# A cross-attention layer on one core: scores between single projections of keys, and the fourth maximum ahead of the third shift

## The chip, the cores and the metric

The kernel runs on one core of a Trainium2 chip. The metric is the device time of one execution in microseconds (us); lower is better. Before the change the median of three runs is 474.09 us (473.77 to 475.57).

## The reference

For 16 batches, x is 100 x 512 and the context is 361 x 512. The layer has 16 heads of 32 columns. All the arithmetic is float32.

```python
a = layer_norm(ctx, ln_gamma, ln_beta)              # over the 512 columns, eps 1e-5
Q = x @ Wq.T;  K = a @ Wk.T;  V = a @ Wv.T          # each split into 16 heads of 32
scores = einsum('bhtd,bhsd->bhts', Q, K) * 32 ** -0.5
scores = where(mask, scores, -inf)
attn = softmax(scores, axis=-1)
out = einsum('bhts,bhsd->bhtd', attn, V) @ Wo.T
return x + tanh(gate) * out
```

## The kernel before

Each engine runs a program written out by hand, in order, and engines meet through semaphores. A product that needs float32 accuracy is done by three matmuls (lines 374 to 377): each operand is split into a high and a low part, and high x high, high x low and low x high are added in PSUM. The high parts are made on ScalarE (ACT), the low parts on VectorE (DVE).

All queries are projected first. Then comes a loop over the batches b = 0 to 13. In step b the kernel does the attention of batch b and, between its pieces, projects keys and values of batch n = b + 1. Each step works on four groups g of four heads. For one group:

- TensorE (PE): `scores(b, g)` (L488) writes 3 chunks of keys x 4 heads x 100 queries into the four banks of ps_s. There is one such set of banks, so it waits until ScalarE has read the group before (`s_kept`).
- ScalarE: `keep_scores(b, g)` (L739) copies the three chunks to `probs` with mask and scale, in three instructions (L745). Later `exponentials(b, g)` (L750, L752) takes exp of the whole group; it waits for the shift of the group.
- VectorE: `column_maximum(b, g)` (L1099) takes the maximum over the three chunks with two instructions (L1101, L1105). `shift(b, g)` (L1108, L1110) subtracts the maximum of all keys. `add_chunks(b, g)` (L1114) adds the three chunks of exponentials (L1118, L1121) for the sums of the softmax.
- GpSimd (POOL): one PARTITION_ALL_REDUCE a group (L921) turns the column maximum into the maximum over all keys, on every partition. It has two buffers and starts after `column_maximum`; `shift` waits for it.

Beside these, a step holds on TensorE `k_projection(n, 0..3)` (L441, twelve matmuls each), `v_projection(n, 0..2)` (L465, twelve each), `probability_sums(b - 1)` (L527), from b = 4 on `out_projection(b - 4)` (L578), and last `values(b, 0..3)` (L505), which wait for the exponentials. `k_projection(n, g)` writes one of two banks and waits until `keep_k` has read it. `out_projection` shares a bank with the keys, so it waits for `keep_k(n, 2)`. The next step's `scores(n, 0)` waits for `keep_k(n, 3)`.

VectorE holds besides `keep_k(n, g)` (L1091, L1095: projected keys out of PSUM), `keep_nT_lo(b + 2, half)` (L1085, L1088: the low part of the next but one context), `invert_sums` (L1124) and `scale_attn` (L1130, L1136; it waits for the inverted sums, which go through DRAM by SyncE's queue), and `finish_out`. ScalarE holds `keep_v`, `keep_nT_hi`, `keep_attn`, and in steps 0 to 10 the statistics of a later context (`key_means`, `key_variances`).

Two kinds of step hold more. Steps 0, 3, 6, 9 and 11 carry `norm_guess` before `shift(b, 0)` and `norm_finish` before `keep_k(n, 0)` on VectorE (small instructions for the layer norm of two or three batches) and a small transpose on TensorE; they are called norm steps below. Steps 4, 8 and 12 carry `split_attn_hi` on ScalarE and `split_attn_lo` on VectorE (L1144), four instructions each; they are called split steps.

The last two batches (b = 14 and 15) have an order of their own, written out after the loop (L651 on TensorE, L875 on ScalarE, L1254 on VectorE). There, one `k_projection` stands between two `scores`.

Of the kernel before, what the change touches and what calls it, by code (L numbers as in the profile page):

```python
# [28 lines left out]
def xattn_program(nc, xT, ctx, ctxT, maskT_in, wqT, wkT, wvT, woT, gamma, beta, gate, outT):  # L29
# [26 lines left out]
    with ExitStack() as stack:  # L56
# [316 lines left out]
        def _(pe):  # L373
# [67 lines left out]
            def k_projection(b, g):  # L441
                if b == 0:

                    if g == 0:
                        pe.wait_ge(w_lo, DC)
                    elif g == G - 1:
                        pe.wait_ge(centred, 2 * DC)
                elif g == 0:

                    pe.wait_ge(k_kept, G * b - 1)  # L450
                    if b >= QB + 2:
                        pe.wait_ge(out_ready, b - QB - 1)
                elif g == 1:
                    pe.wait_ge(k_kept, G * b)
                else:
                    pe.wait_ge(k_kept, G * b + g - 1)
                for k in range(DC):
                    if g == 0:
                        pe.wait_ge(nT_lo, DC * b + k + 1)
                    last = split_product(k_bank(b, g)[:, 0:S_EVEN],  # L460
                                         wkh[:, k, g * P:(g + 1) * P], wkl[:, k, g * P:(g + 1) * P],
                                         nT_h[b % 2][:, k], nT_l[b % 2][:, k], k == 0, k == DC - 1)
                last.then_inc(k_in_psum, 1)
# [24 lines left out]
            def scores(b, g):  # L488


                if b >= 1 or g >= 1:
                    pe.wait_ge(s_kept, SC * (G * b + g))
                if b == LAST:
                    pe.wait_ge(k_kept, G * b + g + 1)
                elif g == 0:
                    pe.wait_ge(k_kept, G * b + G)
                for c in range(SC):
                    for j in range(HG):
                        at = slice(HEAD_DIM * j, HEAD_DIM * (j + 1))
                        last = nc.tensor.matmul(ps_s[0:rows[c], j, c * T:(c + 1) * T],  # L500
                                                kT[at, b % 2, g, c * P:c * P + rows[c]],
                                                q_sb[at, g, b * T:(b + 1) * T], start=True, stop=True)
                last.then_inc(s_in_psum, 1)
# [113 lines left out]
            for b in range(LAST - 1):  # L617
                n = b + 1
                scores(b, 0)
                if b >= 1:  # L620

                    probability_sums(b - 1)
                v_projection(n, 0)
                scores(b, 1)
                k_projection(n, 0)
                k_projection(n, 1)
                scores(b, 2)
                v_projection(n, 1)
                scores(b, 3)
                k_projection(n, 2)  # L630
                k_projection(n, 3)
                for i, (_, _, at) in enumerate(NORM_GROUPS):
                    if i >= 1 and at == b - 1:

                        if b >= 1:
                            pe.wait_ge(attn_kept, b)
                        else:
                            pe.wait_ge(std_kept, 1)
                        std_transpose(i, ps_av)
                v_projection(n, 2)  # L640
                if b >= QB:
                    if b == QB:
                        pe.wait_ge(wo_lo, DC)
                    out_projection(b - QB)
                if b == LAST - 2:
                    scores(LAST - 1, 0)
                for g in range(G):
                    values(b, g)


            b = LAST - 1  # L651
# [28 lines left out]
        def _(act):  # L680
# [40 lines left out]
            def keep_nT_hi(b, half):  # L721
                act.wait_ge(cT_in[half], 16 * b + 16)
                if half == 0:
                    if b == 1:
                        act.wait_ge(xT_used, DC * QN)
                    else:

                        act.wait_ge(v_in_psum, SC * (b - 1))
                at = slice(half * DC // 2, (half + 1) * DC // 2)
                nc.scalar.copy(nT_h[b % 2][:, at, 0:S], cT[:, at]).then_inc(nT_hi, DC // 2)  # L730

            def keep_v(b, c):
                if c == 0:
                    act.wait_ge(rstd_ready, group_of(b) + 1)
                act.wait_ge(v_in_psum, SC * b + c + 1)
                nc.scalar.activation(v_sb[0:rows[c], b % 2, c], v_bank(b, c)[0:rows[c]], ACT.Identity,  # L736
                                     scale=key_all[0:rows[c], b, 1, c:c + 1]).then_inc(v_kept, 1)

            def keep_scores(b, g):  # L739
                if g == 0 and b >= 1 and b != LAST - 1:  # L740

                    act.wait_ge(av_done, b if b < LAST else LAST - 1)
                act.wait_ge(s_in_psum, G * b + g + 1)
                for c in range(SC):
                    nc.scalar.activation(probs_of(b)[:, g, c].rearrange("p (j t) -> p j t", j=HG),  # L745
                                         ps_s[:, :, c * T:(c + 1) * T], ACT.Identity,
                                         bias=key_all[:, b, 0, c:c + 1],
                                         scale=key_all[:, b, 1, c:c + 1]).then_inc(s_kept, 1)

            def exponentials(b, g):  # L750
                act.wait_ge(shifted, G * b + g + 1)
                nc.scalar.activation(probs_of(b)[:, g], probs_of(b)[:, g], ACT.Exp, scale=scale).then_inc(probs_ready, 1)  # L752
# [92 lines left out]
            for b in range(LAST - 1):  # L845
                n = b + 1
                keep_scores(b, 0)
                if b >= 1:
                    keep_attn(b - 1)
                keep_nT_hi(b + 2, 0)  # L850
                keep_v(n, 0)
                keep_scores(b, 1)
                exponentials(b, 0)
                keep_nT_hi(b + 2, 1)
                keep_scores(b, 2)
                exponentials(b, 1)
                keep_v(n, 1)
                keep_scores(b, 3)
                if b % QB == 0 and b >= QB:
                    for g in range(G):  # L860
                        split_attn_hi(b // QB - 1, g)
                exponentials(b, 2)
                for i, (_, _, at) in enumerate(NORM_GROUPS):
                    if i >= 1 and at == b - 1:
                        keep_std(i, ps_av)
                for s in range(B):
                    if STATS_STEP[s] == b:
                        key_means(s)
                exponentials(b, 3)
                keep_v(n, 2)  # L870
                for s in range(B):
                    if STATS_STEP[s] == b:
                        key_variances(s)

            b = LAST - 1  # L875
# [50 lines left out]
        def _(dve):  # L926
# [290 lines left out]
            for b in range(LAST - 1):  # L1217
                n = b + 1
                column_maximum(b, 0)
                if b >= 1:  # L1220
                    invert_sums(b - 1)
                for i, (_, _, at) in enumerate(NORM_GROUPS):
                    if i >= 1 and at == b - 1:
                        norm_guess(i)
                shift(b, 0)
                keep_nT_lo(b + 2, 0)
                column_maximum(b, 1)
                for i, (_, _, at) in enumerate(NORM_GROUPS):
                    if i >= 1 and at == b - 1:
                        norm_finish(i)  # L1230
                keep_k(n, 0)
                keep_k(n, 1)
                shift(b, 1)
                if b >= 1:
                    scale_attn(b - 1)
                column_maximum(b, 2)
                add_chunks(b, 0)
                shift(b, 2)
                if b % QB == 0 and b >= QB:
                    for g in range(G):  # L1240
                        split_attn_lo(b // QB - 1, g)
                column_maximum(b, 3)
                keep_k(n, 2)
                add_chunks(b, 1)
                shift(b, 3)
                keep_k(n, 3)
                add_chunks(b, 2)
                keep_nT_lo(b + 2, 1)
                if b < LAST - 2:
                    add_chunks(b, 3)  # L1250
                if b >= QB:
                    finish_out(b - QB)

            b = LAST - 1  # L1254
# [76 lines left out]
```

## Time and profile before

| | |
|---|---|
| median of three runs | 474.09 us |
| the profiled execution | 474.25 us, its span 472.5 us |
| TensorE matmul (PE) busy | 462.0 us, 98% |
| VectorE (DVE) busy | 392.1 us, 83% |
| ScalarE (ACT) busy | 333.3 us, 71% |
| GpSimd (POOL) busy | 100.9 us, 21% |
| loop over b = 0 to 13, first scores to the first scores of b = 14 | 62.27 to 418.24 us |

A line of the trace gives the engine, the line of the kernel, the operation, what it writes and reads, how often, and in brackets how long the engine was idle before it and which work ended that. PE is matmuls, PEld the load of weights ahead of them. L500 is the matmul of `scores`, L520 of `values`, L533 of `probability_sums`, L375 to L377 of every projection.

### The profile page before, as it was taken

What the parts mean: (1) busy time and instruction counts of PE and PEld (TensorE: products, weight loads), DVE (VectorE), ACT (ScalarE), POOL (GpSimd) and SP (SyncE); (2) the same over time, 40 slices, a digit from 0 to 9 for tenths busy, and PEclk for the clock granted to TensorE, in tenths of its full rate; (3) what the DMA queues carried; (4) which work ended last, traced back from release to release, by engine and by line L of the source; (5) the groups of instructions that cost most, each with busy time, mean ns of one, the idle gap of its engine ahead of it and who ended that gap; (6) DMA issues with size and microseconds to landing.
All of it is one profiled execution on the core that took longest, in us unless ns stands there. A gap on an engine that the chain in (4) does not pass through costs nothing.

```text
span 472.5 us, 13031 instructions
## 1 busy us (share of the span) xinstructions
PE 462.0 (98%) x5487; PEld 396.6 (84%) x5487; DVE 392.1 (83%) x652; ACT 333.3 (71%) x573; POOL 100.9 (21%) x71
## 2 busy tenths in 40 slices
PE   9999999999999899999999999999999999999997
PEld 8989888787878688888888887888888888888876
DVE  6487999787889879798978788997989898889882
ACT  4463677878786877878787887678775775758750
POOL 0000013131222122221312221222222122225700
PEclk9999999999999899999999999999999999999999
DMA  8977431423232150414142330504030224201101
GB/s 254 314 230 247 126 128 34 114 66 101 67 100 68 38 162 1 148 52 140 46 133 83 102 100 13 171 18 136 1 113 24 75 66 120 56 20 41 37 3 69
DMA packets 31906, 45.12 MB, mean 95 GB/s; under 512 B 5768, under 2 KB 24024, under 8 KB 31848
## 3 DMA queue, kind: packets, MB, share of 16 engines
q1 hardware_dynamic: 31848, 44.29, 30.4%
q8 instruction: 43, 0.70, 0.6%
q14 instruction: 15, 0.12, 0.1%
HBM read 40.24 MB, written 4.02 MB: 94 GB/s over the span
## 4 chain that ended last, share of the span: by engine, by line
DVE 38%; PE 37%; ACT 7%; issue 7%; POOL 7%; DMA 3%; SPq 0%; POOLq 0%; DVEq 0%; ACTq 0%
DVE probs L1110 10%; PE ps_w L375 8%; PE ps_w L376 7%; PE ps_w L377 7%; POOL maxima L921 7%; DVE maxima L1101 5%; DVE maxima L1105 5%; PE ps_s L500 3%; DVE prob_sums L1118 3%; DVE kT L1095 3%; ACT ctx_sb L774 2%; DVE prob_sums L1121 2%; PE ps_s L375 2%; ACT probs L745 2%; PE ps_av L520 2%
## 5 line engine op out<-in xcount | busy, mean ns | idle before, releaser
L921 POOL PARTITION_ALL_REDUCE maxima<-maxima x64 | 99.7, 1558 | 327.6 <-DVE maxima L1105 327.6
L745 ACT ACTIVATE probs<-ps_s,key_all 128x400 f32<-128x400 f32 x180 | 110.0, 681 | 23.1 <-PE ps_s L500 21.4
L752 ACT ACTIVATE probs<-probs 128x1200 f32<-128x1200 f32 x60 | 72.5, 1208 | 56.8 <-DVE probs L1110 56.4
L1110 DVE TENSOR_TENSOR probs<-probs,maxima 128x1200 f32<-128x1200 f32 x60 | 84.3, 1405 | 19.2 <-POOL maxima L921 19.2
L500 PEld LDWEIGHTS ps_s<-q_sb,kT 32*128 32x128 f32 (+1 forms) x1536 | 46.7, 181 | 17.7 <-issue 17.0
L500 PE MATMUL ps_s<-q_sb,kT 32*128 32x100 f32 (+1 forms) x1536 | 57.5, 279 | 0.0
L1101 DVE TENSOR_TENSOR maxima<-probs 128x400 f32<-128x400 f32 x60 | 34.7, 578 | 17.3 <-ACT probs L745 17.3
L375 PE MATMUL ps_w<-wqh,wkh 128*128 128x362 f32 x128 | 43.2, 337 | 0.0
L377 PE MATMUL ps_w<-wqh,wkl 128*128 128x362 f32 x128 | 42.5, 332 | 0.0
L376 PE MATMUL ps_w<-wql,wkh 128*128 128x362 f32 x128 | 42.0, 328 | 0.0
L1121 DVE TENSOR_TENSOR prob_sums<-prob_sums,probs 128x400 f32<-128x400 f32 x56 | 40.2, 717 | 1.9
L736 ACT ACTIVATE v_all<-ps_w,key_all 128x512 f32<-128x512 f32 (+1 forms) x47 | 31.8, 677 | 12.9 <-PE ps_w L377 12.9
L1105 DVE TENSOR_TENSOR maxima<-maxima,probs 128x400 f32<-128x400 f32 x60 | 34.5, 575 | 7.0 <-DVE maxima L1101 0.9
L1118 DVE TENSOR_TENSOR prob_sums<-probs 128x400 f32<-128x400 f32 x56 | 40.0, 715 | 0.0
L375 PE MATMUL ps_w<-wvh,nTh 128*128 128x512 f32 (+1 forms) x96 | 39.4, 410 | 0.0
L375 PE MATMUL ps_w<-nTh,wkh 128*128 128x362 f32 x112 | 38.3, 342 | 0.0
L520 PE MATMUL ps_av<-probs,v_all 128*32 128x100 f32 (+1 forms) x1344 | 34.1, 253 | 4.2 <-ACT probs L752 4.1
L376 PE MATMUL ps_w<-wvl,nTh 128*128 128x512 f32 (+1 forms) x96 | 38.0, 396 | 0.0
L375 PE MATMUL ps_w<-wvh,wqh 128*128 128x512 f32 (+1 forms) x92 | 37.8, 411 | 0.1
L377 PE MATMUL ps_w<-wvh,nTl 128*128 128x512 f32 (+1 forms) x96 | 37.8, 393 | 0.0
L520 PEld LDWEIGHTS ps_av<-probs,v_all 128*32 128x32 f32 (+1 forms) x1344 | 29.1, 110 | 9.9 <-ACT probs L752 6.2
L376 PE MATMUL ps_w<-nTl,wkh 128*128 128x362 f32 x112 | 36.8, 329 | 0.0
(174 smaller groups left out, 974.3 us busy)
## 6 DMA issues: line engine op xcount, KB each, us to landing
cT<-in_ctxT SPq DMA_DIRECT2D x32, 361.0 KB, 3.8
ctx_sb<-in_ctx SPq DMA_DIRECT2D x16, 512.0 KB, 3.9
ctx_sb<-in_ctx SPq DMA_DIRECT2D x16, 210.0 KB, 4.3
std_bc<-std_scratch SPq DMA_DIRECT2D x16, 180.5 KB, 3.3
recip_bc<-recip_scratch SPq DMA_DIRECT2D x56, 50.0 KB, 1.9
v_all<-in_xT SPq DMA_DIRECT2D x3, 800.0 KB, 6.8
x_all<-in_xT SPq DMA_DIRECT2D x12, 200.0 KB, 3.5
out_columns_dram<-x_all SPq DMA_DIRECT2D x12, 200.0 KB, 4.4
```

Of the source, the lines that this page charges most:

```text
L375: nc.tensor.matmul(dst, wh, mh, start=start, stop=False)
L376: nc.tensor.matmul(dst, wh, ml, start=False, stop=False)
L377: return nc.tensor.matmul(dst, wl, mh, start=False, stop=stop)
L500: last = nc.tensor.matmul(ps_s[0:rows[c], j, c * T:(c + 1) * T], kT[at, b % 2, g, c * P:c * P + rows[c]], q_sb[at, g, b * T:(b + 1) * T], ...
L520: last = nc.tensor.matmul(ps_av[at, g * T:(g + 1) * T], v_sb[0:rows[c], b % 2, c, h * HEAD_DIM:(h + 1) * HEAD_DIM], probs_of(b)[0:rows[c], ...
L745: nc.scalar.activation(probs_of(b)[:, g, c].rearrange("p (j t) -> p j t", j=HG), ps_s[:, :, c * T:(c + 1) * T], ACT.Identity, bias=key_all ...
L752: nc.scalar.activation(probs_of(b)[:, g], probs_of(b)[:, g], ACT.Exp, scale=scale).then_inc(probs_ready, 1)
L921: nc.gpsimd.partition_all_reduce(rowmax[:, g % 2], colmax[:, g % 2], P, bass.bass_isa.ReduceOp.max).then_inc(rowmax_ready, 1)
L1101: nc.vector.tensor_tensor(colmax[:, g % 2], probs_of(b)[:, g, 0], probs_of(b)[:, g, 1], ALU.max).then_inc(max_partial, 1)
L1105: nc.vector.tensor_tensor(colmax[:, g % 2], colmax[:, g % 2], probs_of(b)[:, g, 2], ALU.max).then_inc(colmax_ready, 1)
L1110: nc.vector.tensor_tensor(probs_of(b)[:, g], probs_of(b)[:, g], rowmax[:, g % 2:g % 2 + 1].to_broadcast([P, SC, GT]), ALU.subtract).then_i ...
L1118: nc.vector.tensor_tensor(prob_sums[:, g], probs[:, g, 0], probs[:, g, 1], ALU.add).then_inc(partly_added, 1)
```

## The change

Only the order of calls inside the loop over b changes, on three engines. No call is added or removed, nothing changes in their bodies, and SyncE's and GpSimd's programs stay as they are.

```diff
 # TensorE
                 scores(b, 1)
                 k_projection(n, 0)
+                scores(b, 2)
                 k_projection(n, 1)
-                scores(b, 2)
+                scores(b, 3)
                 v_projection(n, 1)
-                scores(b, 3)
                 k_projection(n, 2)
                 k_projection(n, 3)
 # ScalarE
                 keep_scores(b, 1)
                 exponentials(b, 0)
-                keep_nT_hi(b + 2, 1)
                 keep_scores(b, 2)
                 exponentials(b, 1)
+                keep_scores(b, 3)
+                keep_nT_hi(b + 2, 1)
                 keep_v(n, 1)
-                keep_scores(b, 3)
                 # here, in split steps: split_attn_hi x 4, then exponentials(b, 2)
 # VectorE
                 # column_maximum(b, 0), invert_sums(b - 1), in norm steps norm_guess
+                keep_nT_lo(b + 2, 0)
                 shift(b, 0)
-                keep_nT_lo(b + 2, 0)
                 column_maximum(b, 1)
                 # here, in norm steps: norm_finish
                 keep_k(n, 0)
+                shift(b, 1)
+                column_maximum(b, 2)
                 keep_k(n, 1)
-                shift(b, 1)
                 if b >= 1:
                     scale_attn(b - 1)
-                column_maximum(b, 2)
+                column_maximum(b, 3)
+                shift(b, 2)
                 add_chunks(b, 0)
-                shift(b, 2)
                 if b % QB == 0 and b >= QB:
                     for g in range(G):
                         split_attn_lo(b // QB - 1, g)
-                column_maximum(b, 3)
+                shift(b, 3)
                 keep_k(n, 2)
                 add_chunks(b, 1)
-                shift(b, 3)
+                add_chunks(b, 2)
                 keep_k(n, 3)
-                add_chunks(b, 2)
                 keep_nT_lo(b + 2, 1)
                 if b < LAST - 2:
                     add_chunks(b, 3)
```

## Rows read from the trace of the kernel before

**Rows 1.** The page, part 1: busy time, share of span, instructions of each engine.
```profile
PE 462.0 (98%) x5487; PEld 396.6 (84%) x5487; DVE 392.1 (83%) x652; ACT 333.3 (71%) x573; POOL 100.9 (21%) x71
```

**Rows 2.** Waits of weight loads, 62 to 424 us: total us, times, longest.
```profile
PEld ps_av L520 <- ACT probs L752: 6.2, 9, 2.4
...
PEld ps_av L533 <- DVE prob_sums L1121: 2.9, 8, 0.8
```

**Rows 3.** Timeline of PE, scores: start us, length us, engine, line, operation.
```profile
62.27 0.89 PE L500 MATMUL ps_s<-q_sb,kT 32*128 32x100 f32 x24
...
239.95 0.89 PE L500 MATMUL ps_s<-q_sb,kT 32*128 32x100 f32 x24
...
265.53 0.89 PE L500 MATMUL ps_s<-q_sb,kT 32*128 32x100 f32 x24
...
270.12 0.89 PE L500 MATMUL ps_s<-q_sb,kT 32*128 32x100 f32 x24
...
275.10 0.89 PE L500 MATMUL ps_s<-q_sb,kT 32*128 32x100 f32 x24
...
278.86 0.89 PE L500 MATMUL ps_s<-q_sb,kT 32*128 32x100 f32 x24
...
418.24 0.89 PE L500 MATMUL ps_s<-q_sb,kT 32*128 32x100 f32 x24
...
428.89 0.89 PE L500 MATMUL ps_s<-q_sb,kT 32*128 32x100 f32 x24
...
431.88 0.89 PE L500 MATMUL ps_s<-q_sb,kT 32*128 32x100 f32 x24
```

**Rows 4.** End of step 3: timeline of PE, then a stretch with its granted clock.
```profile
160.28 1.23 PE L520 MATMUL ps_av<-probs,v_all 128*32 128x100 f32 x24 [2.18 <-ACT probs L752]
...
161.40:162.90 1.50, 1.50 (x28) 1.30 (x24) 1.06 (x3) 1.50 (x6) 0.00 (x0) 0.50 0.00 0
```

**Rows 5.** Timelines of ACT, DVE and POOL in step 8.
```profile
271.08 1.84 ACT L745 ACTIVATE probs<-ps_s,key_all 128x400 f32<-128x400 f32 x3
272.80 1.21 ACT L752 ACTIVATE probs<-probs 128x1200 f32<-128x1200 f32 x1
...
270.89 1.41 DVE L1110 TENSOR_TENSOR probs<-probs,maxima 128x1200 f32<-128x1200 f32 x1 [1.11 <-POOL maxima L921]
272.22 0.91 DVE L1088 TENSOR_TENSOR nTl<-cT,nTh 128x722 fp32r<-128x722 f32 x1
...
273.71 0.57 DVE L1105 TENSOR_TENSOR maxima<-maxima,probs 128x400 f32<-128x400 f32 x1
...
276.08 1.41 DVE L1110 TENSOR_TENSOR probs<-probs,maxima 128x1200 f32<-128x1200 f32 x1 [0.28 <-POOL maxima L921]
...
274.58 1.47 POOL L921 PARTITION_ALL_REDUCE maxima<-maxima  x1 [3.72 <-DVE maxima L1105]
```

**Rows 6.** Timeline of DVE in norm step 6.
```profile
218.52 0.57 DVE L966 TENSOR_SCALAR var_eps<-mean_var 128x9 f32<-128x9 f32 x1
...
220.43 1.40 DVE L1110 TENSOR_TENSOR probs<-probs,maxima 128x1200 f32<-128x1200 f32 x1
```

**Rows 7.** Timelines of POOL and DVE where both are at work.
```profile
259.35 1.47 POOL L921 PARTITION_ALL_REDUCE maxima<-maxima  x1 [2.90 <-DVE maxima L1105]
...
259.47 1.16 DVE L1118 TENSOR_TENSOR prob_sums<-probs 128x400 f32<-128x400 f32 x1
...
439.12 2.35 POOL L921 PARTITION_ALL_REDUCE maxima<-maxima  x1 [0.78 <-DVE maxima L1105]
...
440.06 1.22 DVE L1136 TENSOR_TENSOR attn_all<-attn_all,recip_bc 128x400 f32<-128x400 f32 x1
```

**Rows 8.** Step 8: two pieces of the chain of waits, then the weight load of out_projection.
```profile
282.55 2.18 DVE attn_split L1144 x4
...
285.90 0.50 DVE kT L1095
...
286.52 0.19 PEld L375 LDWEIGHTS ps_w<-attn_split,woh 128*128 128x128 f32 x1 [0.29 <-issue]
```

## The prediction, as put on record before the change was run

> **What bounds the kernel now.** I read the busy shares first: TensorE is busy 98% of the span [rows 1], so a reorder can give back only what TensorE loses, and any new wait on TensorE is paid in full. Next I read who makes it wait: `values` waits for exponentials (6.2 us in 9 places) and `probability_sums` for the added chunks (2.9 us in 8) [rows 2]. The chain of waits runs over VectorE for long stretches, but only its end (fourth exponential, last sum) touches TensorE.
>
> How much is lost, by the starts of the steps' first scores [rows 3]: the loop takes 418.24 - 62.27 = 355.97 us. Step 7 shows no wait on TensorE and takes 265.53 - 239.95 = 25.58. Without its output projection (twelve matmuls; I take 2.28, about a fifth less than the 2.94 of a v_projection, which is what 3.76 between the third and fourth scores leaves after 0.82 of scores) a clean step is 23.3. The transpose in a norm step adds about 0.1; step 0 has no sums and is about 0.8 shorter; step 13 ends its stretch before its `values` (2.2). So clean: 22.6 + 3 x 23.3 + 0.1 + 9 x 25.58 + 0.3 + 23.4 = 346.5. Lost: 9.5 us. The largest piece is the end of step 3: 2.18 us idle, after which the granted clock is 0.50 (1.2 GHz, the lower level) for some 1.5 us [rows 4].
>
> **The change part by part.** All instructions stay, so only waits change. I write times as t, from the first scores of a step, and use step 8 (t = 0 at 265.53).
>
> *TensorE.* The number of switches between scores and projections stays. Old: second scores at t 4.59, then 4.98 with two k_projections, then 3.76 with a v_projection, fourth scores at 13.33 [rows 3]. New: one k_projection between scores, which the tail shows at 431.88 - 428.89 = 2.99. So third scores at 7.58, fourth at 10.57, output projection at 286.52 - 265.53 = 20.99 as before [rows 8].
>
> *ScalarE under these.* A copy of scores takes 1.84 (1.72 until the next instruction), an exponential 1.09 to the next [rows 5]; 2.81 a group against 2.99. The copy of group 1 runs t 5.55 to 7.39, in time for 7.58. Group 0's exponential then ends at 8.36, and the copy of group 2 (its scores done at 8.5) at 10.4, in time for 10.57 by less than 0.2 us. So in an ordinary step the third and fourth scores cost nothing, or up to 0.3 each step; I take 0.05 for nine steps: **0.4** (0 to 2.7).
>
> *keep_nT_lo ahead of shift 0.* It takes 0.82 of VectorE and falls into the 1.11 idle before that shift [rows 5], so in ordinary steps it is free. In norm steps there is no such hole: norm_guess fills it, 218.52 to 220.43 [rows 6]. There shift 0 moves to t 4.18 + 1.91 + 0.82 = 6.91, ends at 8.32; exponential 0, which now stands ahead of the copy of group 2, ends at 9.46; the copy at 11.30; the fourth scores start at about 11.4 instead of 10.57. Old, two projections hid this. Price 0.85 x 5 steps (0.7 in step 0): **4.1** (0.6 to 1.2 each, 3.0 to 6.0).
>
> *Maxima and shifts.* From the start of a column maximum's second instruction to the shift it is 276.08 - 273.71 = 2.37 [rows 5]. New: that instruction at t 7.54 for group 1, shift 1 at 9.91 to 11.3; group 2's at 11.89, GpSimd from 12.76. keep_k 1, then scale_attn at 12.9, inside GpSimd's time. What that costs rows 7 show: an addition begun 0.12 after GpSimd took 1.16 where 0.57 is usual, and scale_attn 1.22. So scale_attn ends at 14.0, the fourth maximum is issued by 15.1 (scores 3 are copied by 14.3: exponential 1 waits for shift 1 and holds that copy), shift 2 runs to 16.5. GpSimd's fourth reduction falls on shift 2, waits for it (2.35 instead of 1.47, [rows 7]) and ends near 17.9; the addition after shift 2 pays 0.65 in turn and add_chunks 0 ends at 18.2. Shift 3 then ends at 19.5, the fourth exponential (behind statistics) at about 21.0. `values` of group 3 is due at 22.8 in the shortest step. So the 9.5 us of old waits go.
>
> *Split steps.* Their four splits (2.18) stand between add_chunks 0 and shift 3: 18.2 + 2.18 + 1.32 + 0.50 puts keep_k 2 at 22.3. Old, keep_k 2 began at 285.90 and the output projection's weights loaded at 286.52, hardly late [rows 8]; now two instructions of add_chunks and shift 3 stand ahead of it, while shift 2 begins only 0.5 earlier than before (15.1 for 15.6). The output projection is due at 20.99: 1.3 late, x 3: **3.9** (0.35 without the delays by GpSimd, to 1.6; 1.0 to 4.8).
>
> *Norm steps' ends.* norm_finish (about as long as the guess) delays keep_k 0, which now stands ahead of shift 1. By the same chain keep_k 2 ends at 22.2, where TensorE, itself 0.95 late, wants it at 21.95: 0.25 x 3 in steps 6, 9, 11. Step 3 has no output projection as cushion: keep_k 3 and the last sums are 0.4 and 0.45 late; step 0's last sums 0.3. Together **1.9** (0 to 3.5).
>
> Queues: SyncE's work is released at most earlier; scale_attn waits at t 12.9 for its DMA as it did in step 7. Tail unchanged.
>
> **One rule against the rows.** GpSimd and VectorE hold each other up: 1.16 for an addition of usually 0.57, 2.35 for a reduction of usually 1.47 [rows 7]. The Trainium skill ("SBUF — State Buffer", section "SBUF: two separate sides") has an exclusive lock on a shared port pair, kept for a whole instruction, so the loser fully blocks. The reduction's 2.35 behind a shift agrees. The addition's does not: in full it would have ended at 261.4 and ended at 260.63. What the rule in full would give stands under the rivals.
>
> **The sum.** -9.5 + 4.1 + 3.9 + 1.9 + 0.4 = +0.8. On the profiled execution (474.25, its span 472.5 and 1.75 around it) that is 475.05. It lies 0.16 above the median, so **474.9 us**, no change: the waits at the ends of steps are given back at the fourth scores and the output projection. About 0.5% (2.4 us) is what a measurement of this kernel tells from no change; this case, 48%, lies in 471.7 to 476.5.
>
> **Rivals.**
> *A, faster (20%).* GpSimd takes no time from VectorE at the new places. scale_attn ends at 13.4, add_chunks 0 at 17.3, keep_k 2 in split steps at 21.4: 0.4 x 3; norm ends 0.3 in all; the rest as above: 1.2 + 0.3 + 4.1 + 0.2 = 5.8, net -3.7, 470.4. For it: usually such instructions take 0.57. Against: rows 7.
> *B, slower (30%).* The fourth scores wait in every step. It decides from where exponential 0 ends later than about t 8.5, with shift 0 later than 7.4, or where a copy's hand-over to TensorE needs over 0.15. Then the nine other steps pay 0.4 to 0.5 each: +4, 478.9. For it: a margin below 0.2, and the moved keep_nT_lo meets GpSimd's first reduction. Against: the tail holds 2.99 with the same pair of instructions on ScalarE.
> *C, the lock in full (2%, by the skill's rule).* Each two-input instruction of VectorE begun under a reduction waits for its end: scale_attn +0.76, add_chunks 0 another 0.9. keep_k 2 is then 1.7 later in all steps: 1.7 x 3 (split), 1.7 x 3 (norm), about 4 in steps 0 and 3, 3.4 in steps 1 and 2, some 2 elsewhere: +20, 494.
> *D, the change doesn't advance the chain.* If the fourth maximum still comes at t 18, old waits stay and 4.1 is added: 478; counted with B.
>
> **The range.** Bounds of the unknown costs: 4.0 to 17. All low ends together, or all high ones, are unlikely; 8 in 10 is 470.8 to 478.6, which takes in most of A and B. Faster by over 0.5%: 20%; within: 48%; slower: 32%.
>
> **What would show it.** L520 no longer waits for ACT and L533 for DVE in the loop; no granted clock below 1 near 161. In steps 0, 3, 6, 9, 11 the fourth scores' weights wait for ACT L745 by 0.7 to 1.0. In steps 4, 8, 12 the output projection's first weights wait for DVE L1095 by about 1.3. Reductions of group 3 take 2.35, the addition after shift 2 1.2. Wrong if a step without norm or split is longer than 25.7, or if split steps stay under 26.

## The result: slower by half a per cent, within the forecast's range

The changed kernel takes 477.17 us (median of seven runs, 476.46 to 477.68), the kernel before 474.61 beside it (seven runs). The ratio is 1.0053, 95% interval 1.0038 to 1.0068. The forecast was 474.9 us, range 470.8 to 478.6, with no change as the likeliest case. The time lies in the range; the ratio lies just beyond the border between the forecast's "within 0.5%" and "slower", so the direction was missed by a little: +0.8 us was forecast, and +2.6 came (medians), +3.3 between the two profiled spans.

**The profile after.** First the page, part 1, and the waits of matmuls in the loop (us in total, times, longest); the last line is the matmuls' wait that the loop had before.

```profile
span 475.8 us, 13031 instructions
...
PE 460.4 (97%) x5487; PEld 396.5 (83%) x5487; DVE 395.0 (83%) x652; ACT 332.2 (70%) x573; POOL 112.7 (24%) x71
...
PE ps_w L375 <- DVE kT L1095: 5.1, 5, 2.0
PE ps_s L500 <- ACT probs L745: 2.9, 5, 0.7
PE ps_s L500 <- DVE kT L1095: 1.0, 2, 0.7
PE ps_av L533 <- DVE prob_sums L1121: 0.6, 2, 0.3
...
PE ps_av L520 <- ACT probs L752: 4.1, 4, 2.2
```

The waits of `values` (L520) on exponentials, 4.1 us of matmuls before (6.2 us counted at the weight loads [rows 2]), have left the matmuls' table; 0.8 us is left at the weight loads. The sums (L533) still wait 0.28 in steps 1 and 4. In place of the old waits stand two new kinds: the output projection (L375) and the next scores (L500) wait for `keep_k`, and the fourth scores wait for ScalarE's copy. GpSimd's busy time grew by 11.8 us [rows 1] though its 64 reductions are the same: reductions issued while VectorE has a shift running wait for it.

Second, the scores on TensorE after, against [rows 3]: first scores of the loop, step 8 whole, and first scores of step 9 and of b = 14; then the first matmul of the output projection in steps 4 and 8.

```profile
61.78 0.89 PE L500 MATMUL ps_s<-q_sb,kT 32*128 32x100 f32 x24
...
265.20 0.89 PE L500 MATMUL ps_s<-q_sb,kT 32*128 32x100 f32 x24
...
269.79 0.89 PE L500 MATMUL ps_s<-q_sb,kT 32*128 32x100 f32 x24
...
272.79 0.89 PE L500 MATMUL ps_s<-q_sb,kT 32*128 32x100 f32 x24
...
275.78 0.89 PE L500 MATMUL ps_s<-q_sb,kT 32*128 32x100 f32 x24
...
292.19 0.89 PE L500 MATMUL ps_s<-q_sb,kT 32*128 32x100 f32 x24
...
303.52 0.89 PE L500 MATMUL ps_s<-q_sb,kT 32*128 32x100 f32 x24 [0.65 <-ACT probs L745]
...
421.56 0.89 PE L500 MATMUL ps_s<-q_sb,kT 32*128 32x100 f32 x24
...
181.15 0.42 PE L375 MATMUL ps_w<-attn_split,woh 128*128 128x400 f32 x1 [2.02 <-DVE kT L1095]
...
287.63 0.42 PE L375 MATMUL ps_w<-attn_split,woh 128*128 128x400 f32 x1 [1.31 <-DVE kT L1095]
```

The loop takes 421.56 - 61.78 = 359.78 us for 355.97 before; what lies ahead of it is 0.5 shorter and what lies behind it equal (54.2 and 54.3). In step 8 the scores stand 2.99 apart, and the step takes 26.99 for 25.82 before, 1.31 of it the wait of the output projection. The fourth scores of norm step 9 wait 0.65.

Third, VectorE and GpSimd in step 8, which answer to [rows 5, 7].

```profile
269.37 1.31 DVE L1088 TENSOR_TENSOR nTl<-cT,nTh 128x722 fp32r<-128x722 f32 x1
...
278.08 1.16 DVE L1136 TENSOR_TENSOR attn_all<-attn_all,recip_bc 128x400 f32<-128x400 f32 x1
...
280.32 1.40 DVE L1110 TENSOR_TENSOR probs<-probs,maxima 128x1200 f32<-128x1200 f32 x1
281.64 1.23 DVE L1118 TENSOR_TENSOR prob_sums<-probs 128x400 f32<-128x400 f32 x1
...
285.57 1.40 DVE L1110 TENSOR_TENSOR probs<-probs,maxima 128x1200 f32<-128x1200 f32 x1
286.89 0.59 DVE L1095 SCALAR_TENSOR_TENSOR kT<-std_bc,kv_bias,ps_w 128x361 f32<-128x361 f32 x1
...
269.06 1.47 POOL L921 PARTITION_ALL_REDUCE maxima<-maxima  x1 [11.37 <-DVE maxima L1105]
...
277.96 1.47 POOL L921 PARTITION_ALL_REDUCE maxima<-maxima  x1 [2.90 <-DVE maxima L1105]
280.70 2.35 POOL L921 PARTITION_ALL_REDUCE maxima<-maxima  x1 [1.27 <-DVE maxima L1105]
```

`keep_nT_lo` (L1088) begins 0.31 after the first reduction and takes 1.31 where it took 0.91 before [rows 5]. `scale_attn` (L1136) begins 0.12 after a reduction and takes 1.16; the last reduction begins under shift 2 and takes 2.35; the addition behind that shift takes 1.23. Shift 3 starts at t 20.37 (forecast 20.4), and `keep_k(n, 2)` ends at 22.28 (22.3).

Fourth, the output projection of step 4 and its clock (columns as in [rows 4]: stretch, busy times, then granted clock, DMA share, GB/s).

```profile
179.00:182.00 3.00, 0.98 (x6) 0.89 (x6) 2.97 (x5) 1.92 (x5) 0.00 (x0) 1.00 0.00 0
182.00:184.50 2.50, 2.50 (x9) 2.10 (x7) 2.47 (x6) 2.42 (x7) 0.00 (x0) 0.53 0.02 7
184.50:187.20 2.70, 2.70 (x97) 2.52 (x96) 1.56 (x4) 0.00 (x0) 0.00 (x0) 0.80 0.56 184
```

After 2.02 us of idle TensorE the granted clock falls to 0.5, the lower of the two levels (1.2 GHz), from about 182.2 on. The two means, 0.53 over 2.5 us and 0.80 over 2.7 us, add up to some 3.4 us at that level. Step 4 is 29.73 us long. In these two profiled executions the half clock that stood at the end of step 3 before [rows 4] has not gone; it has moved to the end of step 4.

It is not in every execution. The mean granted clock of the whole span is 0.996 in the profiled execution, which has this one fall. Of the seven executions of the changed kernel three show 0.996 and take 477.60 to 477.68 us; four show 0.999 or 1.0 and take 476.46 to 477.17. So by the mean clock the fall comes in three of seven, and the kernel is slower than before (474.61) without it too.

### The profile page after: what moved, and what is told of

Same layout as the page of the kernel before. It is cut to its first block, busy times and chain, and to the rows that moved or that the text cites. A ratio compares the mean times of both kernels' runs of the same rounds, so it can differ in the third digit from the quotient of the medians.

```text
span 475.8 us, 13031 instructions
## 1 busy us (share of the span) xinstructions
PE 460.4 (97%) x5487; PEld 396.5 (83%) x5487; DVE 395.0 (83%) x652; ACT 332.2 (70%) x573; POOL 112.7 (24%) x71
## 4 chain that ended last, share of the span: by engine, by line
PE 55%; DVE 35%; issue 4%; ACT 3%; POOL 1%; DMA 1%; DVEq 0%; POOLq 0%; ACTq 0%
PE ps_w L375 13%; PE ps_w L376 11%; PE ps_w L377 11%; DVE probs L1110 9%; PE ps_s L500 6%; PE ps_av L520 5%; DVE maxima L1101 4%; DVE kT L1095 3%; DVE maxima L1105 3%; DVE prob_sums L1118 3%; ACT probs L745 2%; DVE attn_all L1136 2%; PE ps_s L375 2%; DVE prob_sums L1121 2%; PE ps_s L376 2%
## 5 line engine op out<-in xcount | busy, mean ns | idle before, releaser
L921 POOL PARTITION_ALL_REDUCE maxima<-maxima x64 | 111.4, 1740 | 319.5 <-DVE maxima L1105 319.5
L500 PEld LDWEIGHTS ps_s<-q_sb,kT 32*128 32x128 f32 (+1 forms) x1536 | 46.2, 179 | 20.1 <-ACT probs L745 9.9
L500 PE MATMUL ps_s<-q_sb,kT 32*128 32x100 f32 (+1 forms) x1536 | 56.9, 277 | 3.9 <-ACT probs L745 2.9
L375 PE MATMUL ps_w<-wqh,wkh 128*128 128x362 f32 x128 | 43.9, 343 | 0.0
L1118 DVE TENSOR_TENSOR prob_sums<-probs 128x400 f32<-128x400 f32 x56 | 41.1, 733 | 0.0
L375 PE MATMUL ps_w<-wvh,nTh 128*128 128x512 f32 (+1 forms) x96 | 39.4, 411 | 0.0
L375 PE MATMUL ps_w<-nTh,wkh 128*128 128x362 f32 x112 | 38.2, 341 | 0.0
L375 PE MATMUL ps_w<-wvh,wqh 128*128 128x512 f32 (+1 forms) x92 | 37.7, 410 | 0.1
L377 PE MATMUL ps_w<-nTh,wkl 128*128 128x362 f32 x112 | 36.5, 326 | 0.0
L377 PE MATMUL ps_w<-wvh,wql 128*128 128x512 f32 (+1 forms) x92 | 36.1, 392 | 0.0
L376 PE MATMUL ps_w<-wvl,wqh 128*128 128x512 f32 (+1 forms) x92 | 36.0, 391 | 0.0
```

What stands on the lines that cost most here:

```text
L375: nc.tensor.matmul(dst, wh, mh, start=start, stop=False)
L376: nc.tensor.matmul(dst, wh, ml, start=False, stop=False)
L377: return nc.tensor.matmul(dst, wl, mh, start=False, stop=stop)
L921: nc.gpsimd.partition_all_reduce(rowmax[:, g % 2], colmax[:, g % 2], P, bass.bass_isa.ReduceOp.max).then_inc(rowmax_ready, 1)
L1118: nc.vector.tensor_tensor(prob_sums[:, g], probs[:, g, 0], probs[:, g, 1], ALU.add).then_inc(partly_added, 1)
```

## The experiments

Ten kernels ran, each beside the kernel before. A loop is measured as above, between the first scores of b = 0 and of b = 14 in the profiled execution.

**1. keep_k 2 ahead of the splits, in split steps alone.**

```diff
                 add_chunks(b, 0)
+                if b in (4, 8, 12):
+                    keep_k(n, 2)
                 if b % QB == 0 and b >= QB:
                     ...                          # split_attn_lo x 4
                 shift(b, 3)
-                keep_k(n, 2)
+                if not (b in (4, 8, 12)):
+                    keep_k(n, 2)
```

> The kernel after, with keep_k(n, 2) moved ahead of split_attn_lo and shift 3 in steps 4, 8 and 12 only. Theory 1 (the new wait of the output projection behind keep_k 2): steps 8 and 12 go from 26.99 to 25.5 us, and step 4 from 29.7 to about 26.0, because its 2.02 us idle and the lower clock behind it go too; together 6.5 us less than the kernel after, ratio to the kernel before about 0.992. Rival (the fourth exponential or the next step's scores take the wait over, since shift 3 is 0.5 us later): the idle time turns up ahead of L520 or L500, and no more than 2 us are won.

Measured: 472.38 us, ratio 0.9952 (0.9937 to 0.9968); loop 354.14, 5.6 less than after. Steps 8 and 12 take 25.61, step 4 takes 26.83. The two ordinary split steps gave what theory 1 said; step 4 kept 0.64 of a wait, for which the profile names no releaser, ahead of the output projection. Its first matmul starts at 179.97, and VectorE's splits, which it reads, end at 179.87 (177.60 + 2.27), so the splits themselves are what it waits for now. One place in VectorE's order, three times in the loop, turns this change from a loss into a gain.

**2. The same in step 4 alone.** Diff as above with `b == 4`.

> The same move in step 4 only. Theory 1: steps 8 and 12 stay at 26.99 us, step 4 goes from 29.7 to about 26.0; 3.7 us less than the kernel after, ratio about 0.998. Where step 4 lost only what 8 and 12 lose (1.45 each), it is 1.5 us and the ratio 1.002.

Measured: 474.88 us, ratio 1.0009 (0.9997 to 1.0021): 2.3 less than after, between the two forecasts. In the profile step 4 takes 26.81, 2.9 less, and its clock stays at the upper level:

```profile
182.00:185.00 3.00, 3.00 (x104) 2.58 (x107) 2.93 (x7) 3.00 (x7) 0.00 (x0) 1.00 0.00 0
```

Steps 8 and 12 keep their 26.99 (285.23 us: 1.32 idle). So step 4 lost twice what each of the others loses (1.38, from experiment 1): its longer wait, and the clock behind it. All eleven executions here have a mean clock of 0.999 or 1.0. That the medians differ by less than the profiles fits this: only three of the seven executions of the kernel after seem to have the fall.

**3. The copy of group 2 ahead of exponential 0 in norm steps.**

```diff
-                exponentials(b, 0)
-                keep_scores(b, 2)
+                if b in (0, 3, 6, 9, 11):
+                    keep_scores(b, 2)
+                    exponentials(b, 0)
+                else:
+                    exponentials(b, 0)
+                    keep_scores(b, 2)
```

> The kernel after, with the copy of group 2 (keep_scores(b, 2)) ahead of exponentials(b, 0) on ScalarE in the five norm steps. The wait of the fourth scores (0.5 to 0.75 us in each of steps 0, 3, 6, 9, 11; 3.2 together) goes. Theory 1 (VectorE sets the end of these steps, by keep_k 2 and keep_k 3): the same time is then waited at the output projection of steps 6, 9, 11 and at the next step's scores in 0 and 3, and the total changes by less than 0.7 us. Rival (the fourth scores' wait is a loss of its own, as the prediction added it up): 3 us less than the kernel after, ratio about 0.999.

Measured: 476.55 us, ratio 1.0040 (1.0024 to 1.0056); loop 359.81, after 359.78. The first three rows are the matmuls that waited in steps 6, 9 and 11, the fourth is the first scores of step 4 (`keep_k` is line 1099 here):

```profile
235.20 0.42 PE L375 MATMUL ps_w<-attn_split,woh 128*128 128x400 f32 x1 [1.02 <-DVE kT L1099]
...
314.54 0.42 PE L375 MATMUL ps_w<-attn_split,woh 128*128 128x400 f32 x1 [0.89 <-DVE kT L1099]
...
366.74 0.42 PE L375 MATMUL ps_w<-attn_split,woh 128*128 128x400 f32 x1 [0.87 <-DVE kT L1099]
...
157.63 0.89 PE L500 MATMUL ps_s<-q_sb,kT 32*128 32x100 f32 x24 [1.07 <-DVE kT L1099]
```

The fourth scores no longer wait at all; the output projection of step 9 waits 0.89 where it waited 0.17 after, and the scores of step 4 1.07 where 0.65. The wait moved to the next place, and the loop is the same to the tenth of a microsecond. The rival, 3 us won, is out. The median is 0.6 below that of the kernel after, though the loop gained nothing; one of these six executions has a mean clock below 0.999, against three of seven there.

**4. keep_nT_lo back behind shift 0 in norm steps.** The line `keep_nT_lo(b + 2, 0)` stands behind `shift(b, 0)` for b in (0, 3, 6, 9, 11), ahead of it elsewhere.

> The kernel after, with keep_nT_lo(b + 2, 0) back behind shift 0 in the five norm steps, ahead of column_maximum 1. Shift 0 is then 0.82 us earlier and the fourth scores wait no longer; every later instruction of VectorE keeps its place in time. Theory 1: as for the copy put first, the wait moves to the step's end, total within 0.7 us of the kernel after. Rival: 3 us less.

Measured: 477.85 us, ratio 1.0069 (1.0047 to 1.0090), loop 359.94; waits of 1.01, 0.90 and 0.87 at the output projections, as in experiment 3. Two different ways to take the same wait away give the same nothing in the loop. The median lies 1.3 above that of experiment 3; four of these six executions have a mean clock of 0.992 to 0.996, one of six there.

**5. VectorE's end of step reordered.**

```diff
                 add_chunks(b, 0)
+                keep_k(n, 2)
                 ...                              # the splits in split steps
                 shift(b, 3)
-                keep_k(n, 2)
                 add_chunks(b, 1)
-                add_chunks(b, 2)
                 keep_k(n, 3)
-                keep_nT_lo(b + 2, 1)
+                add_chunks(b, 2)
                 if b < LAST - 2:
                     add_chunks(b, 3)
+                keep_nT_lo(b + 2, 1)
```

> The kernel after, with VectorE's order at the end of every step changed: keep_k(n, 2) ahead of the splits and shift 3, keep_k(n, 3) ahead of add_chunks 2, add_chunks 3 ahead of keep_nT_lo(b + 2, 1). Theory 1 (keep_k 2, keep_k 3 and the last sums set the ends): beside what the move in the split steps alone gave (5.6 us of the loop), the ends of steps 6, 9, 11 (0.6 together), of steps 0 and 3 (1.05) and the sums' waits (0.6) go; the fourth scores' waits (3.2) stay. Loop 352 us for 359.8, ratio 0.990. Rival (the fourth exponential becomes the end, since shift 3 is 0.5 us later): L520 waits again, ratio 0.994 or above.

Measured: 470.18 us, ratio 0.9904 (0.9886 to 0.9922); loop 352.12, as theory 1 said. The matmuls' waits no longer name an exponential or `keep_k`; what is left is mostly the fourth scores' wait, 3.1 us.

**6. Both: that order and the copy first in norm steps.**

> That order, and the copy of group 2 ahead of exponentials(b, 0) in the norm steps. Alone, the copy put first won under 1 us, since the step's end waited instead. Theory 1: with keep_k 2 no longer late it now wins what it removes, up to 3.2 us more: loop 349 us, ratio 0.983. Rival (another wait, such as the splits' attn_lo or exponential 3, stands right behind): under 1 us more than the order alone.

Measured: 468.07 us, ratio 0.9858 (0.9841 to 0.9876); loop 349.98. The edit of experiment 3, which by itself left the loop at 359.81 for 359.78, takes 2.1 us off it on top of the reordered end. Two thirds of the 3.2 us were hidden behind `keep_k`, not absent. The rest meets other waits: the fourth exponential (0.35 ahead of `values` in step 3) and the sums (0.35 in each of steps 1 and 4).

**7. VectorE's new order alone**, TensorE and ScalarE as in the kernel before.

> The kernel before, with VectorE's new order alone (TensorE and ScalarE as before). The fourth scores come at t 13.3 and their copy by 16.2, so the fourth maximum, and shift 2 behind it, wait for it until about 16.7; shift 3 ends near 21 and keep_k 2 after it near 21.5, in every step from 4 on. Theory 1: the output projection waits about 0.5 us in ordinary steps and more in split steps, values wait in steps 0 to 3: 6 to 10 us slower than before, ratio 1.013 to 1.02. Rival (VectorE's order costs nothing, the packed scores do): ratio 1.00.

Measured: 491.94 us, ratio 1.0369 (1.0339 to 1.0400). The direction held, the size was twice the forecast. The output projections wait 0.70 in ordinary steps, 1.2 to 1.3 in norm steps and 2.9 in split steps; the first scores of steps 1 to 4 wait 1.07 to 1.21.

```profile
PE ps_w L375 <- DVE kT L1095: 15.3, 10, 2.9
PE ps_s L500 <- DVE kT L1095: 4.8, 5, 1.2
```

In step 8 the fourth maximum waits 0.94 for the copy of the fourth scores, and shift 2 starts at t 16.75 (forecast 16.7) instead of 15.12 in the kernel after. So here the fourth maximum ahead of shift 2 pays only if the fourth scores come early. Part of the excess is the clock. The profiled execution, the fastest, has one fall, in step 3:

```profile
136.13 0.89 PE L500 MATMUL ps_s<-q_sb,kT 32*128 32x100 f32 x24 [1.21 <-DVE kT L1095]
...
137.90:140.00 2.10, 2.05 (x12) 1.47 (x13) 1.47 (x3) 2.10 (x4) 0.02 (x1) 0.52 0.85 246
```

Three executions have a mean clock of 0.997 and take 490.7 to 491.0 us, two have 0.993 and take 492.9 and 493.0, one has 0.986 and takes 495.5.

**8. TensorE's and ScalarE's new order alone**, VectorE as in the kernel before.

> The kernel before, with TensorE's and ScalarE's new order alone. Theory 1: keep_k 2 stands ahead of shift 3 again, so no step waits at the output projection by more than 0.2, the fourth scores are in time (shift 0 is not behind keep_nT_lo), and the waits of before at the values shrink by the 0.5 us that the maxima come earlier: ratio 0.993 to 1.00. Rival (scores packed closer cost by themselves): ratio above 1.005.

Measured: 475.61 us, ratio 1.0024 (1.0013 to 1.0035). Neither forecast: a small loss. The profiled execution is the slowest of twelve (477.06) and the only one with a mean clock below 1.0.

```profile
PE ps_av L520 <- ACT probs L752: 3.9, 4, 1.7
PE ps_w L375 <- DVE kT L1095: 1.5, 3, 0.8
PE ps_s L500 <- ACT probs L745: 0.8, 2, 0.4
```

The waits at `values` stay (3.9 us on matmuls, 4.1 before) instead of shrinking by the 0.5 a step that I expected, and three split steps wait for `keep_k`. The trace of step 8 shows why the maxima come no earlier:

```profile
277.49 0.59 DVE L1095 SCALAR_TENSOR_TENSOR kT<-std_bc,kv_bias,ps_w 128x361 f32<-128x361 f32 x1 [0.87 <-PE ps_w L377]
```

In VectorE's old order `keep_k(n, 1)` stands ahead of shift 1, and TensorE now does `scores(b, 2)` before the projection that it keeps. It waits 0.87 for that projection (0.42 before) and begins at t 10.98 for 9.67, and shift 1, behind it, begins at t 11.49 for 10.55. Packed scores alone bring nothing; both parts are needed, and together they still lose until `keep_k(n, 2)` moves up (experiments 1 and 5).

**9. scale_attn out of the reduction.**

```diff
                 column_maximum(b, 2)
-                keep_k(n, 1)
                 if b >= 1:
                     scale_attn(b - 1)
+                keep_k(n, 1)
                 column_maximum(b, 3)
```

> The kernel after, with scale_attn ahead of keep_k(n, 1) instead of behind it: it is then issued before GpSimd's third reduction begins. Theory 1 (a two-input instruction of VectorE begun just after a reduction pays about 0.6 us): scale_attn takes 0.57 instead of 1.16 us and keep_k 1 stays 0.59; the rest of VectorE's step is up to 0.6 earlier, the output projection waits 0.7 instead of 1.31 in steps 8 and 12 and not at all in 6, 9, 11, and with step 4's idle time down to 1.4 its low clock may go: 3 to 4.5 us less than the kernel after, ratio about 0.997. Rival (scale_attn is long for another reason, such as its DMA, or the reduction is held up in turn): it stays above 1 us or the reduction grows by 0.5, and the ratio stays at 1.004 or above.

Measured: 474.79 us, ratio 1.0005 (0.9996 to 1.0015), 2.4 less than after, where 3 to 4.5 were forecast. In step 8:

```profile
275.69 0.57 DVE L1136 TENSOR_TENSOR attn_all<-attn_all,recip_bc 128x400 f32<-128x400 f32 x1
276.17 0.59 DVE L1095 SCALAR_TENSOR_TENSOR kT<-std_bc,kv_bias,ps_w 128x361 f32<-128x361 f32 x1
277.03 0.57 DVE L1101 TENSOR_TENSOR maxima<-probs 128x400 f32<-128x400 f32 x1 [0.27 <-ACT probs L745]
...
276.06 1.52 POOL L921 PARTITION_ALL_REDUCE maxima<-maxima  x1 [2.90 <-DVE maxima L1105]
```

`scale_attn` takes 0.57, the reduction 1.52, `keep_k` under the reduction 0.59: so the long 1.16 was the meeting with GpSimd. But only 0.24 of the 0.59 reaches the output projection (1.08 idle for 1.31; 0.7 was forecast), mostly because the fourth maximum now waits 0.27 for its copy. In step 4 the idle time is 1.77 and the clock stays full: the step is 1.8 us shorter, more than half of what the profiled loop gains (356.50 for 359.78).

**10. All of it**: experiment 6, experiment 9, and `keep_k(n, 2)` directly behind `shift(b, 2)`, ahead of `add_chunks(b, 0)`.

> The best order so far (keep_k and sums ahead, copy first in norm steps) with scale_attn ahead of keep_k(n, 1), and with keep_k(n, 2) directly behind shift 2, under GpSimd's fourth reduction, and add_chunks 0 after it. By theory 1 VectorE saves 0.6 and up to 0.5 us a step, but that counts only where it still ends last: steps 0 and 3 (0.8 and 1.1 us of waits), 4 (0.64, the splits). Loop 348 us for 350, ratio 0.981. Rival (ScalarE's fourth exponential, or the order's margin of 0.2 at the fourth scores, ends those steps): no change from 0.986.

Measured: 465.76 us, ratio 0.9816 (0.9797 to 0.9836); loop 409.74 - 62.15 = 347.59, as theory 1 said. It beats both kernels. What TensorE's matmuls still wait in the loop:

```profile
PE ps_w L375 <- DVE nTl L1092: 0.4, 1, 0.4
PE ps_w L375 <- DVE wql L1092: 0.4, 1, 0.4
```

## Why the prediction was nearly right, and where not

*The loss to win back, 9.5 us: right.* I put the clean loop at 346.5 us. Experiment 10 has two waits of 0.4 left and takes 347.59.

*Fourth scores in norm steps, 4.1 forecast: 3.2 measured* (distances of third to fourth scores of 3.48, 3.55, 3.74, 3.71 and 3.71 for 2.99). The mechanism is as forecast. Shift 0 of step 9 starts at t 6.91 and the fourth scores at 11.33, for 6.91 and 11.4 in the forecast. As a term of the sum it was treated wrongly: I added it beside the steps' ends as if both were independent, while VectorE's chain set the end of these steps whatever the scores did. Experiments 3, 4 and 6 show that.

*Ordinary steps, 0.4 forecast: nothing.* Scores stand 2.99 apart and no such step is longer than 25.58 (the sign of being wrong was 25.7); rival B did not come about. The margin below 0.2 us held, and keep_nT_lo, which does meet the first reduction (1.31 for 0.91), fits its hole.

*The output projection in split steps, 1.3 each, 3.9 in all.* Steps 8 and 12: 1.31 each. That it fits to the hundredth is luck: the recorded sum 18.2 + 2.18 + 1.32 + 0.50 is 22.2 and not 22.3, which makes 1.2. Step 4: this is the term that failed. I took step 8 for all three. Step 4 idles 2.02 and then runs at the lower clock: it took 6.09 us from the projection's first matmul to the next step's scores, step 8 4.56, so 1.53 more. Experiment 2 shows the sum of both. The prediction named the clock at step 3 as a saving [rows 4] and gave no price to its return. It also put that stretch at some 1.5 us, the window that it had looked at; in the trace before, the clock is 0.98 of full over 157.0 to 160.2, 0.50 up to 163.0 and 0.91 up to 166.0, which makes some 3.4 us at the lower level, as in step 4 after. With 6.2 us in the profiled execution the term lies above its own bound of 4.8; without the clock, as in four of the seven executions, it is 4.6. Why step 4 idles 0.7 longer was readable before. The second instruction of its second `column_maximum` begins 1.04 after the first (0.67 in step 8), and the reduction 1.22 after that (0.87); in the trace before it is 1.05 and 1.21. What causes that wasn't tried.

*Ends of norm steps, 1.9 forecast (0 to 3.5): about 3.7 measured.* Steps 6, 9 and 11 pay 0.4 each beyond the fourth scores for 0.25, step 3 1.0 and the sums behind it 0.5, steps 0 and 1 0.5 each. By now the bookkeeping is rough.

*GpSimd and VectorE.* All the prices held: scale_attn 1.16 (forecast 1.2), addition 1.23 (1.2), reduction 2.35. Rival A, which had them at nothing, is out, and experiment 9 shows the cause. Rival C, the rule of the Trainium skill ("SBUF — State Buffer", section "SBUF: two separate sides") taken in full, is out too: scale_attn ended at 279.24 while the reduction ran to 279.43, so the loser was not blocked for the whole instruction. The other direction agrees with the rule: the reduction gave way to the shift.

The sum with measured terms: -9.5 + 3.2 + (1.31 + 1.31 + 2.02 + 1.53) + 3.7 = +3.6 us, for +3.8 of the loop. Two of four terms lie above their bounds, by 1.4 and 0.2 us; the total stayed in its range because the two others came in 1.3 below their forecasts and the range was wide. That part is luck.

## What to carry to other kernels

When one engine is 98% busy, list for each of its waits what waits directly behind; the gain of an edit is what is left after the second in line, and an edit that gives nothing alone can give most of its size once the one behind it is gone (here 2.1 of 3.2 us). When the maxima and shifts of a chain are pulled forward, look at what they were pulled past: here a 0.5 us `keep_k`, whose reader is the busy engine, stood behind 2.18 us of splits already and then stood behind the 1.32 us of shift 3 as well, while no matmul of the loop waited for the fourth exponential. Price each odd step of a loop by its own rows and not by a sister's, and give a stall of the matrix engine the price of the clock that may follow.

## What the runs showed of the hardware

An instruction of VectorE with two SBUF inputs begun 0.12 us after a 1.47 us reduction on GpSimd takes 0.59 longer (1.16 for 0.57, the median of its 14 uses in the kernel before). Begun 0.22 after, it takes 0.54 longer (1.11 for 0.57, `add_chunks` before, at 279.81), and begun 0.31 after, 0.40 longer (1.31 for 0.91, `keep_nT_lo`). In all three the delay is over 0.71 to 0.76 us after the reduction's start; begun 0.97 after (experiment 9, 277.03) an instruction takes its usual 0.57. So, as an estimate from these rows, the reduction holds such an instruction up in about its first half only. One whose second operand is in PSUM takes its usual 0.59, begun 0.11 after the reduction (experiment 9). Small instructions of the layer norm do not fit: a TENSOR_SCALAR (L969) begun 0.91 after the reduction takes 0.58 (step 9 after, 296.96), where one without a reduction beside it takes 0.17 (39.39). A reduction issued under a 1.40 us shift ends 0.88 later than usual.

Of the clock: it fell to its lower level after idle stretches of 2.18 us (step 3 before), 2.02 (step 4 after), 1.72 (step 3 in experiment 8) and, in step 3 of experiment 7, after 1.21 and 0.28 us with 1.5 us of matmuls between them (the rows there). It stayed at its upper level after 1.77 (experiment 9, step 4) and after three stretches of 2.9 (experiment 7, for example the stretch below, 2.90 idle ahead of 296.13).

```profile
292.00:300.00 8.00, 5.10 (x89) 4.22 (x91) 7.92 (x13) 5.41 (x14) 0.00 (x0) 1.00 0.00 0
```

By the mean clocks it falls in some executions of one and the same kernel and not in others. In the kernel after the medians of the two kinds lie 1.0 us apart. In experiment 7 a further fall costs 1.6 to 2.2 us, an estimate that takes each 0.003 to 0.004 of mean clock for one fall. So the length of one stall does not say whether the clock falls. What decides it was not tried and stays open.
